# First phase of an audio tower kernel: written out without a loop, output projection applied to the values, second statistics ahead of the gate scores

## The diff under test

In the first phase the hardware loop is gone: all 20 periods are written out. `wvo` is applied to the normed input before retrieval: a new `values` multiplies the transposed input by `wvo`, `save_values` copies the product to `xn_v`, and keys and retrieval read `xn_v`. `retrieve` has its operands swapped, so that its result lies with the frames on the partitions, goes to bank `P_O` and is added to the residual from there; `project`, `save_ret` and `ret_t` are gone. `xn` has one buffer in place of two. VectorE does the second statistics (`stats2_of`, `means2`, `variance2`) ahead of `read_scores`, and `norm2` right after `choose`, not at the end of the period. GpSimd raises `rstd2` after 2 of its 16 sends, not after 9. The places are read out of `P_O` at the end of their period by `read_places`, and no longer by `send_places` in the period after.

```diff
...
-        xn = [sb(f"xn{u}", [L, TILES, C]) for u in range(2)]
+        xn = sb("xn", [C, TILES, C])
+        xn_v = [sb(f"xn_v{u}", [L, TILES, C]) for u in range(2)]
-        ret_t = sb("ret_t", [C, PTOK])
...
         def steps(eng, step):
-            for it in range(6):
-                step(it, it // 2, it % 2)
-            with eng.Fori(0, (B - 6) // 2) as i:
-                for u in range(2):
-                    step(i * 2 + (6 + u), i + 3, u)
-            for it in range(B, B + 4):
+            for it in range(B + 4):
                 step(it, it // 2, it % 2)
...
                     pool.wait_ge(ids_ready, b + 1)
                     pool.wait_ge(share_ready, b + 1)
                     pool.sem_inc(passed_pool, 1)
-                    send_rows(*s5, range(9))
+                    send_rows(*s5, range(2))
                 if s3:
                     b = s3[0]
...
                         pool.wait_ge(xn2_ready, b)
                     nc.gpsimd.tensor_tensor(rstd2, ve2, half_neg[:], ALU.pow).then_inc(rstd2_ready, 1)
                 if s5:
-                    send_rows(*s5, range(9, 11))
+                    send_rows(*s5, range(2, 11))
                 if s1:
                     b = s1[0]
...
                         act.wait_ge(s_psum, 2 * b - 2)
                     nc.scalar.copy(xn_t[v][:, hf * HTOK:(hf + 1) * HTOK], P_S[:, 0:HTOK]).then_inc(xn_t_ready, 1)
-                def save_ret(b, o):
+                def save_values(b, v, used, o):
                     hf = HALVES[o]
-                    act.wait_ge(r_psum, 2 * b + o + 1)
-                    if positive(2 * b):
-                        act.wait_ge(o_psum, 2 * b)
-                    nc.scalar.copy(ret_t[:, hf * HTOK:(hf + 1) * HTOK], P_QR[:, 0:HTOK]).then_inc(ret_ready, 1)
+                    act.wait_ge(v_psum, 2 * b + o + 1)
+                    if positive(2 * b - 2):
+                        act.wait_ge(r_psum, 2 * b - 2)
+                    nc.scalar.copy(xn_v[v][:, hf * HT:(hf + 1) * HT, :].rearrange("p t c -> p (t c)"), P_QR[0:L, :]).then_inc(v_ready, 1)
                 def save_q(b, v, used, o):
                     hf = HALVES[o]
...
                 def norm1(b, v, used):
                     act.wait_ge(shift1_ready, b + 1)
-                    if positive(2 * b - 2):
-                        act.wait_ge(r_psum, 2 * b - 2)
+                    if positive(2 * b):
+                        act.wait_ge(xn_t_psum, 2 * b)
+                        act.wait_ge(xn_dec_ready, b)
                     act.sem_inc(passed_act, 1)
                     for t in range(TILES):
-                        last = nc.scalar.activation(xn[v][:, t, :], resid[0:L, b, t * C:(t + 1) * C], ACT.Identity,
+                        last = nc.scalar.activation(xn[0:L, t, :], resid[0:L, b, t * C:(t + 1) * C], ACT.Identity,
                                                     scale=rstd1[:, t:t + 1], bias=shift1[:, t:t + 1])
                     last.then_inc(xn_ready, 1)
...
                     act.wait_ge(xn_ready, b + 1)
                     if positive(2 * b - 2):
                         act.wait_ge(g_psum, 2 * b - 2)
-                    nc.scalar.activation(xn_dec[v][:], xn[v][:], ACT.Copy, scale=mask[:, 0:1]).then_inc(xn_dec_ready, 1)
+                    nc.scalar.activation(xn_dec[v][:], xn[0:L], ACT.Copy, scale=mask[:, 0:1]).then_inc(xn_dec_ready, 1)
                 def sigmoids(b):
...
                         act.wait_ge(share_ready, b)
                     nc.scalar.activation(top_sig[:], top_val[:], ACT.Sigmoid).then_inc(share_sig, 1)
-                if s3:
-                    save_ret(s3[0], 0)
                 if s2:
                     save_xn_t(*s2, 0)
                 if s1:
                     save_h(s1[0], 0)
-                if s3:
-                    save_ret(s3[0], 1)
                 if s4:
                     save_xn2_t(*s4, 0)
                 if s2:
                     save_xn_t(*s2, 1)
                 if s4:
                     save_xn2_t(*s4, 1)
+                if s2:
+                    save_values(*s2, 0)
+                if s4:
                     gates(s4[0], 0)
                 if s2:
+                    save_values(*s2, 1)
                     save_q(*s2, 0)
                     decay_keys(*s2)
                 if s4 and last_batch(s4[0]):
...
                                                            scalar=decay_len[:, 0:1], in1=part,
                                                            op0=ALU.mult, op1=ALU.add).then_inc(state_step, 1)
-                def send_places(b, z, used):
+                def read_places(b):
                     dve.wait_ge(place_psum, b + 1)
                     nc.vector.tensor_tensor(place[:], P_O[0:L, 0:TILES * E].rearrange("p (j e) -> p j e", e=E),
                                             region_s.unsqueeze(1).to_broadcast([L, TILES, E]), ALU.add).then_inc(place_read, 1)
+
+                def send_places(b, z, used):
+
                     nc.vector.tensor_reduce(assigned_sum[:], assigned[:].rearrange("p j e -> p e j"), AX.X, ALU.add).then_inc(place_step, 1)
                     dve.wait_ge(place_step, 4 * b + 1)
                     dve.wait_ge(place_read, b + 1)
...
                 if s3:
                     states(s3[0], s3[1], 1)
                     decay_queries(s3[0], s3[1], 1)
+                    add_half(s3[0], 0, P_O, r_psum, h2_ready)
                 if s4:
                     low_half(*s4)
                 if s5 and not last_batch(s5[0]):
                     send_places(*s5)
+                if s3:
+                    add_half(s3[0], 1, P_O, r_psum, h2_ready)
+                    stats2_of(s3[0])
+                    means2(s3[0])
+                    variance2(s3[0])
                 if s4:
                     read_scores(s4[0])
-                if s3:
-                    add_half(s3[0], 0, P_O, o_psum, h2_ready)
-                if s4:
                     best_scores(s4[0])
                     hidden(s4[0], 0)
                     choose(s4[0])
                 if s3:
-                    add_half(s3[0], 1, P_O, o_psum, h2_ready)
-                    stats2_of(s3[0])
+                    norm2(*s3)
                 if s4:
                     hidden(s4[0], 1)
-                if s3:
-                    means2(s3[0])
                 if s4 and last_batch(s4[0]):
                     first_rows(*s4)
+                    read_places(s4[0])
                     send_places(*s4)
                 if s2:
                     decay_queries(s2[0], s2[1], 0)
-                if s3:
-                    variance2(s3[0])
                 if s1:
                     means1(s1[0])
                 if s2:
...
                     hidden(s4[0], 3)
                 if s4 and not last_batch(s4[0]):
                     first_rows(*s4)
+                    read_places(s4[0])
                 if s1:
                     shift_of(s1[0])
-                if s3:
-                    norm2(*s3)
                 if isinstance(it, int) and 1 <= it < SPLITS:
                     if it == 1:
                         low_weights(0)
...
                     if o == 0 and positive(2 * b):
                         pe.wait_ge(prob_ready, 2 * b)
                     for j in range(HT):
-                        last = nc.tensor.transpose(P_S[:, j * L:(j + 1) * L], xn[v][:, HT * HALVES[o] + j, :], ident_s[0:L, 0:L])
+                        last = nc.tensor.transpose(P_S[:, j * L:(j + 1) * L], xn[0:L, HT * HALVES[o] + j, :], ident_s[0:L, 0:L])
                     last.then_inc(xn_t_psum, 1)
                 def retrieve(b, w, used, o):
...
                     pe.wait_ge(state_step, 7 * b + (7 if o else 4))
                     pe.wait_ge(q_dec_ready, 2 * b + o + 1)
-                    if o == 0:
-                        pe.wait_ge(q_ready, 2 * b + 2)
-                    if positive(2 * b + o):
-                        pe.wait_ge(ret_ready, 2 * b + o)
-                    for j in range(HT):
-                        c = HT * HALVES[o] + j
-                        tok = slice(c * L, (c + 1) * L)
-                        dst = P_QR[:, j * L:(j + 1) * L]
-                        last = nc.tensor.matmul(dst, xn[w][:, c, :], prob[w][:, tok], start=True, stop=(c == TILES - 1))
-                        if c < TILES - 1:
-                            last = nc.tensor.matmul(dst, state[w][:, c, :], q_dec[w][:, tok], start=False, stop=True)
-                    last.then_inc(r_psum, 1)
-
-                def queries(b, v, used, o):
-                    pe.wait_ge(xn_t_ready, 2 * b + o + 1)
-                    if positive(2 * b + o):
-                        pe.wait_ge(q_ready, 2 * b + o)
-                    if positive(2 * b):
-                        pe.wait_ge(ret_ready, 2 * b)
-                    cols = slice(HALVES[o] * HTOK, (HALVES[o] + 1) * HTOK)
-                    nc.tensor.matmul(P_QR[:, 0:HTOK], wqk[:], xn_t[v][:, cols], start=True, stop=True).then_inc(q_psum, 1)
-
```

(50 more changed lines are left out.)

## The computation

```python
h = einsum('bfl,l,lk->bfk', frames(x), window, mdct)
# retention on n = layernorm(h)
q, k, v = n @ q_w, n @ k_w, n @ v_w
scores = einsum('btc,bsc->bts', q, k) * where(s > t, decay ** max(s - t - 1, 0), 0)
h = h + einsum('bts,bsc->btc', scores, v) @ o_w.T * out_scale
# experts on n = layernorm(h)
shared = silu(n @ sw1) * (n @ sw3) @ sw2
scores = n @ gate_w.T
idx = top_k(scores + biases, 2)             # which two experts
p = sigmoid(top_k(scores, 2)); p = p / sum(p)
h = h + sum_k p_k * ((silu(n @ w1[idx_k]) * (n @ w3[idx_k])) @ w2[idx_k]) + shared
```

## Where the time went without the edit

| | |
|---|---|
| median of 3 runs | 892.0 us (891.29 to 892.73) |
| profiled execution, its own time | 895.2 us |
| its span | 893.3 us |
| TensorE matmul busy | 769.7 us (86%) |
| VectorE busy | 598.8 us (67%) |
| GpSimd busy | 567.3 us (64%) |
| ScalarE busy | 441.8 us (49%) |

### One profiled run, no edit

The page is one execution under the profiler, slowest core; times in us unless marked ns, Lnnn a source line. Parts: engine busy times, 40 slices in busy tenths (PEclk is TensorE's granted clock), DMA queues, the critical chain, the costliest instruction groups (busy, mean ns, idle before and its releaser), DMA issues. The chain is left out here.

```text
span 893.3 us, 22654 instructions
## 1 busy us (share of the span) xinstructions
PE 769.7 (86%) x6614; PEld 662.1 (74%) x6615; DVE 598.8 (67%) x2363; ACT 441.8 (49%) x711; POOL 567.3 (64%) x554
## 2 busy tenths in 40 slices
PE   4589999999999989999886649999999989999880
PEld 4477787778877777778765428998989978888770
DVE  5367778876797768777977485555545556666654
ACT  1555667655755665566654413444444434444330
POOL 2111466766576566666675777777777777776771
PEclk9899999998999988999999669999999999999995
DMA  7000111221121211411111152333333378889886
GB/s 274 23 23 24 49 35 54 64 60 46 39 63 55 58 32 54 101 37 31 37 42 31 44 146 74 108 104 104 102 109 105 102 187 226 221 230 223 215 174 172
DMA packets 104380, 86.59 MB, mean 97 GB/s; under 512 B 12790, under 2 KB 94116, under 8 KB 104055
## 3 DMA queue, kind: packets, MB, share of 16 engines
q1 hardware_dynamic: 81328, 47.53, 21.8%
q0 software_dynamic: 16192, 31.30, 11.9%
q10 hardware_dynamic: 6791, 6.99, 2.4%
HBM read 44.78 MB, written 42.32 MB: 98 GB/s over the span
## 5 line engine op out<-in xcount | busy, mean ns | idle before, releaser
L465 POOL DMA_INDIRECT routed<-rows,dst x256 | 261.7, 1022 | 136.9 <-issue 135.1
L505 POOL DMA_INDIRECT results<-state,x_in x190 | 189.0, 995 | 65.3 <-issue 51.6
L676 ACT COPY q_t<-bank 128x512 f16<-128x512 f16 x125 | 73.2, 586 | 185.5 <-PE bank L1343 182.7
L1103 PE MATMUL bank<-q_t,w_h 128*128 128x256 f16 x500 | 138.6, 277 | 0.5 <-ACT q_t L676 0.5
L1105 PE MATMUL bank<-q_t,w_l 128*128 128x256 f16 x500 | 138.2, 276 | 0.0
L1104 PE MATMUL bank<-q_t,w_h 128*128 128x256 f16 x500 | 138.1, 276 | 0.0
L1061 DVE TENSOR_TENSOR xn_t<-q_dec,bank 128x512 f32<-128x512 f32 x62 | 42.6, 686 | 62.6 <-ACT q_dec L683 60.3
L1061 DVE TENSOR_TENSOR q_dec<-q_t,bank 128x512 f32<-128x512 f32 x63 | 43.2, 686 | 49.7 <-ACT q_t L683 49.5
L1072 DVE TENSOR_SCALAR state<-bank,x_in 128x128 f32<-128x128 f32 x190 | 57.9, 346 | 22.4 <-PE bank L1365 10.0
L505 POOL DMA_INDIRECT results<-state,ret_t x60 | 58.3, 972 | 20.0 <-issue 16.5
L1365 PE MATMUL bank<-w_s,q_dec 128*128 x504 | 67.8, 278 | 2.6 <-DVE q_dec L1061 2.6
(11 more groups left out here) (160 smaller groups left out, 1911.4 us busy)
## 6 DMA issues: line engine op xcount, KB each, us to landing
x_in<-routed SPq DMA_DIRECT2D x95, 132.0 KB, 2.2
x_in<-x_t SPq DMA_DIRECT2D x16, 480.5 KB, 3.6
xn<-results SPq DMA_DIRECT2D x15, 420.0 KB
xn_dec<-results SPq DMA_DIRECT2D x14, 420.0 KB
out<-resid SPq DMA_DIRECT2D x10, 420.0 KB
routed<-rows,dst POOLq DMA_INDIRECT x256
ret_t<-routed SPq DMA_DIRECT2D x30, 132.0 KB
results<-state,x_in POOLq DMA_INDIRECT x190, 2.9
```

Of the source, the lines that this page charges most:

```text
L465: nc.gpsimd.indirect_dma_start(routed, bass.IndirectOffsetOnAxis(dst[v][:, n:n + 1], 0), rows[v][:, k, j, :], None, bounds_check=ROWS - 1, ...
L505: nc.gpsimd.indirect_dma_start(results, bass.IndirectOffsetOnAxis(xg[v][:, j, C:C + 1].bitcast(I32), 0), y_s[v % YS][:, j, :], None, bound ...
L676: nc.scalar.copy(xg_t[v % 2], P_T[v % 2][:].bitcast(F16)[:, 0:2 * R].rearrange("p (h r) -> p h r", h=2)).then_inc(xg_t_ready, 1)
L1103: nc.tensor.matmul(to, w_high, x[:, 0, :], start=True, stop=False)
```

## Timing with the edit

Change in run time: -2.5%.

The kernel after takes 872.59 us (median of 4 runs, 871.25 to 873.33), against 891.64 us before (4 runs, 889.68 to 892.73): faster. The ratio of the medians is 0.9786, the ratio on record 0.9753, with a 95% interval of 0.9713 to 0.9793 that holds both. The forecast was 880 us, 867 to 893. The profiled execution has a span of 869.4 us, 23.9 us under that of before, so the trace shows a few microseconds more than the medians do.

What follows compares the result with a forecast made beforehand. The prediction took TensorE to bound the first phase. Gains of 7 us from less waiting, 6 from the loop and 2 to 3 at the phase's end, less 3 for retrieval, made about 12 us: 880 us, range 867 to 893.

Steps and rivals of the forecast that it cites:

- TensorE sets the pace: First phase: TensorE's matmuls are busy 26.28 of 28.00 us in an undisturbed period; other engines have 5 to 10 us to spare.
- 0.5 us gained per period by less waiting: First phase: VectorE gets the residual earlier and fills its gate wait with statistics; 0.5 us in 14 periods, 7 us gained.
- Less 3 us for the wider retrieval: Retrieval on TensorE: as many matmuls, 128 columns in place of 120, 0.2 us more per period, 3 us lost.
- Writing the loop out: First phase without its loop: two or three disturbed periods of 4 to 5 us should go, half counted, 6 us gained.
- The end of the phase: End of first phase, TensorE busy 17.39 of 25.00 us: a copy and a matmul less in the chain, 2 to 3 us gained.
- The second phase as before: Second phase: starts about 12 us earlier and runs as before.
- The feared wait: Retrieval's second half waits for VectorE's addition of the first: 1 us in 15 periods, lowered clock, 905 us; slower given 0.17.

## Review

### Why the prediction was right, and which terms were off

The kernel went from 891.64 to 872.59 us, for two reasons of about the same size. The first is VectorE's order: with the projection moved to the values, the residual is ready early, its statistics fill the time in which VectorE had waited 4 us per period for the gate scores (50.1 us over twelve periods before, 0.3 after), and the norm leaves the period's end. With only statistics, norm and GpSimd's power put back in their old places the new kernel took 896.21 us, 23.6 us more. About 10 us of that pay for the projection's move, so that order and move together are worth 13.4 us without the loop (886.04 us for the old kernel written out, 872.59 us) and 8.1 us with it (893.29 and 885.2 us). The second is the loop: written out it saves 7.3 us in the old kernel and 12.6 us in the new. The kernel before took 893.29 us beside these later runs, so a difference to 872.59 us can hold some 1.5 us of that.

The prediction was 880 us, with 867 to 893 as the range, which held the time of before as well. That the sum came within 8 us is in part luck: gains that were put too small stand against a loss in the fill that was not foreseen.

- **TensorE sets the pace.** Right. An undisturbed period went to 26.81 us, of which the profile shows 0.63 us idle between the transposes' halves and little more. Part of what TensorE gained is waiting for VectorE: before, its matmuls waited 6.1 us for the feed-forward's products between 120 and 460 us, after for none that the profile lists.
- **0.5 us gained per period by less waiting, 7 us.** The mechanism was right, the filled wait for the gate and the norm gone from the end, but the term was too small. Against the kernel before with only its loop written out (27.50 us per period) the gain is 0.69 us, against the undisturbed periods of the loop (27.85 us) 1.04 us, against those behind a turn about 1.5 us or more, and against the last two periods that were written out ahead of the loop (28.70 and 28.63 us) 1.8 us, the cause of which is not shown. I had counted only TensorE's listed idle time; its matmuls were also spaced wider. The last two expanding products of the feed-forward took 1.6 to 1.9 us before, of which 0.22 and 0.51 are listed as idle, and 1.21 after. With the old kernel only written out they took 1.61 us, so that 0.40 of the 0.69 us lie there.
- **Less 3 us for the wider retrieval, with 128 columns in place of 120.** Did not come; it had been estimated by the columns. Two pairs of the retrieval's matmuls take 0.44 us before, with 120 columns, and after, with 128.
- **Writing the loop out, 6 us, as half of two or three long periods of 4 to 5 us.** There were two, 4.1 and 7.4 us above the undisturbed 27.85. With the loop alone taken out of the kernel before it took 886.04 against 893.29 us, 7.3 us. With the loop alone put back into the kernel after it took 885.2 us, 12.6 us more. The term fits the first, and is half of what the loop is worth in the new kernel. There VectorE stood 11.8 us in all behind four turns, 2.4 us in the old kernel, where its 2.14 us norm ran right ahead of the turn.
- **The end of the phase, 2 to 3 us for a copy and a matmul less in the chain.** The number came, 3.2 us less from the last full periods to the first row of results (103.9 and 100.7 us), but not for that reason. With the copy and the matmul gone and the old order put back, the same stretch took 108.5 us; it is the order that shortened it.
- **The second phase as before.** Off by 2.4 us in the profiled executions, 350.2 and 352.6 us. Over the profiles of all seven kernels it took 349.0 to 354.5 us, so 2.4 us say little.
- **Not counted at all: the fill.** In the first periods little overlaps, so the two value products and their copies stand in the chain ahead of the queries; in the new kernel they take from 30.45 to 34.96 us. The first retrieval starts at 45.77 us in place of 42.10, and that of the fifth period 3.1 us later. In the profiles of three kernels with the old projection the first retrieval starts at 42.10 to 44.03 us, in those of four with the new at 45.58 to 47.72 us.
- **Not seen at all: that the projection on the values loses time without the new order.** I put gains down to a copy and a matmul less on the chain. Written out and without the new order the new form took 896.21 us, 10.2 us more than the old form written out (886.04 us). Where all of the 10.2 us lie is not shown: an undisturbed period is 0.26 us longer (27.76 and 27.50 us). It pays only as what lets the order change; the new order on the old projection took 983.9 us.
- **The feared wait, which was to make the kernel slower (905 us).** The second half of the retrieval needs the first half's addition by VectorE. It starts without idle time in the twelve periods: in one of them the addition runs from 149.07 to 149.76 us, the matmuls start at 150.38 us. In the two periods behind them TensorE did wait for it, 0.48 and 1.63 us.

So two terms, the gain per period and the loop, were too small, one loss did not come, one gain came for another reason, and a loss in the fill that was not foreseen took part of it back.

### What to carry to other kernels

Look for the engine that waits for a result early in a period and is then packed to its end: work that is ready can go into the wait, even where the list of waits names no engine that this wait holds up. Ask first what must move so that the work is ready; here that move cost 10 us alone and allowed an order worth 24. In a loop whose period is bound by one engine, look at what each engine does right ahead of the turn and right behind it: here a long instruction was moved away from the turn, and what the loop costs went from 7.3 to 12.6 us. The idle time behind the turns fits that, though it was not tried alone.

### What the runs showed of the hardware that was not expected

Behind each of four turns of the loop VectorE stood 2.7 to 3.1 us without a releaser that the profile shows, in the kernel after with its loop kept. The Trainium skill ("Runtime: NRT & Kernel Launch", section on instruction fetch mechanics) says that a taken branch whose target is outside the fetched window makes the engine fetch that page by DMA before it can go on. The trace agrees: a packet of the queue that the profile's page lists as "q14 instruction" starts inside each of the four gaps, 0.7 to 0.9 us after VectorE's last instruction; for which engine it was the trace does not say. Written out, none of these gaps is left.

The same loop also cost 0.3 us in periods that begin without a turn: 27.10 against 26.81 us in the new kernel, 27.85 against 27.50 in the old. One place is ScalarE's copy between the halves of the transposes, for which TensorE is idle 0.76 us in the loop and 0.63 us written out. Why the copy comes later there was not tried.

With the loop kept in the new kernel, a gap of 2.89 us on TensorE was followed by a lowered granted clock (0.57 in 318.3 to 322 us, 0.50 in 330 to 334 us) and a period of 35.05 us, 7.95 above an undisturbed one; one of 0.98 us by full clock and a period of 28.53 us. The clock, more than the gap, made the long period. The gap's length alone does not decide it: in the old kernel a gap of 0.40 us behind a turn was followed by a clock of 0.50 in 215 to 219 us and a period of 31.94 us.

In six of the seven kernels GpSimd stood an extra 2.31 us ahead of one send, and the period behind it was the longest of the ten that the loop had held: 27.68 us in the new kernel against 26.81, 28.55 us in the old kernel written out against 27.50. The cause of this stop is not shown.
